# A gated layer kernel: product blocks laid in pairs and summed by one VectorE reduction per chunk, routing kept as a sign, the gate applied before o's scale

## What was changed

- The products are written in pairs: block 2i and 2i+1 of a chunk alternate element by element. `sum_terms` reduces the eight blocks of a chunk with one `tensor_reduce` over two axes into `z_sum` (the memory of `y_raw`). Four reductions replace three adds, and TensorE does one transpose for each chunk in place of four accumulating ones.
- The transposes of the sums stand after g's projection, where they stood before it.
- Routing: q and k are stored once as they are, and once times a sign (2u, u = +-0.5); the two columns replace the two 0/1 selections. A factor 1/2 in the score mask makes up for it. GpSimd writes the first copy straight into `qke`, with one instruction in place of two for the sine part; VectorE writes the second, `signed_copy`, in place of `expand`.
- VectorE multiplies o by the gate before o's power is ready, then by the power.
- ScalarE makes the gate and the copies of qe and ke before the last rounding of kv.

The diff (the import and a list of semaphore names left out):

```diff
...
@@ -114,8 +115,7 @@
         nmr2 = sb("nmr2", 1)
         z = sb("z", L)
         ad = sb("ad", RH)
-        u = sb("u", RH)
-        sel = sb("sel", 2, RH, RATIO)
+        u = sb("u", 2, RH)
         th = sb("th", RH)
         th1 = sb("th1", RH)
         rth1 = sb("rth1", RH)
@@ -142,14 +142,15 @@
         anti = z_terms[:, CH - 1, L:L + P]
         d_first = z_terms[:, CH - 1, L + P:L + P + 1]
 
+        y_raw = sb("y_raw", CH, P)
+        z_sum = y_raw
         yT_p = parts("yT", CH, P)
         qk_sb = sb("qk_sb", 2 * RH, HDK)
         rot_a = sb("rot_a", 2 * RH, HDK)
         rot_b = sb("rot_b", 2 * RH, HDK)
         v_sb = sb("v_sb", DV)
-        y_raw = sb("y_raw", CH, P)
         gate_sb = sb("gate_sb", DV)
-        qke = sb("qke", 2 * RH, RATIO * HDK)
+        qke = sb("qke", 2 * RH, HDK, RATIO)
         qeT = sb("qeT", CH, P)
         keT = sb("keT", CH, P)
         out_sb = sb("out_sb", 2, L)
...
@@ -284,15 +285,12 @@
                     ins = nc.tensor.transpose(dst[:, c * P:(c + 1) * P], src(c), ident)
                 ins.then_inc(last, 1)
 
-            def add_transposed(h1):
+            def transpose_sums(h1):
 
 
                 for c in range(CH):
-                    eng.wait_ge(sum_done[max(c, 1)], h1 + 1)
-                    for i in range(NROT):
-                        ins = nc.tensor.matmul(bank[2][:, c * P:(c + 1) * P], z_terms[:, c, i * ROW:(i + 1) * ROW], ident,
-                                               is_transpose=True, start=(c == 0 and i == 0), stop=(i == NROT - 1),
-                                               skip_group_check=True)
+                    eng.wait_ge(sum_done[c], h1 + 1)
+                    ins = nc.tensor.transpose(bank[2][:, c * P:(c + 1) * P], z_sum[:, c, :], ident)
                 ins.then_inc(xo_ps, 1)
 
             def conv(p, lc, h1):
@@ -442,7 +440,7 @@
                 if back:
                     eng.wait_ge(u_ready, h + 1)
                     eng.wait_ge(qk_copied, h + 1)
-                    nc.tensor.matmul(bank[6][:, 0:RH], rank, u[:, :], start=True, stop=True).then_inc(cnt_ps, 1)
+                    nc.tensor.matmul(bank[6][:, 0:RH], rank, u[:, 0, :], start=True, stop=True).then_inc(cnt_ps, 1)
                 if pre and h != -1:
                     eng.wait_ge(qn_ready, h + 3)
                     if front:
@@ -450,7 +448,7 @@
                     transpose4(bank[2], lambda c: qn[:, c * P:(c + 1) * P], qT_ps)
                 if back:
                     if can_wait(h):
-                        eng.wait_ge(o_normed, h)
+                        eng.wait_ge(o_gated, h)
                     project(bank[4], yT_p, w_all_p, V0, DV, v_ps, y_low, h + 1)
                 if tail:
                     eng.wait_ge(gated_ready, h)
@@ -461,25 +459,26 @@
                     transpose4(bank[7], lambda c: gated[:, c * P:(c + 1) * P], gatedT_ps)
                 if h == -1:
                     prepare_logit_weights()
+                if back:
+                    if can_wait(h):
+                        eng.wait_ge(mask_done[2], h)
+                    if h == 0:
+                        eng.wait_ge(g_low, 1)
+                    project(bank[5], yT_p, w_all_p, G0, DV, g_ps, y_low, h + 1)
                 if front:
                     if pre and h != -1:
                         eng.wait_ge(qx_ready, h + 3)
-                    add_transposed(h + 1)
+                    transpose_sums(h + 1)
                 if h == -1:
                     eng.wait_ge(qn_ready, h + 3)
                     transpose4(bank[0], lambda c: qn[:, c * P:(c + 1) * P], qT_ps)
                     prepare_value_weights()
                 if back:
-                    if can_wait(h):
-                        eng.wait_ge(mask_done[2], h)
-                    if h == 0:
-                        eng.wait_ge(g_low, 1)
-                    project(bank[5], yT_p, w_all_p, G0, DV, g_ps, y_low, h + 1)
                     eng.wait_ge(qke_ready, h + 1)
-                    transpose4(bank[3], lambda c: qke[:, 4 * c:4 * c + 4, :], qeT_ps)
+                    transpose4(bank[3], lambda c: qke[:, 4 * c:4 * c + 4, :, :], qeT_ps)
                     if tail:
                         eng.wait_ge(gatedT_ready, h)
-                    transpose4(bank[7], lambda c: qke[:, RH + 4 * c:RH + 4 * c + 4, :], keT_ps)
+                    transpose4(bank[7], lambda c: qke[:, RH + 4 * c:RH + 4 * c + 4, :, :], keT_ps)
                 if tail:
                     if h == 1:
                         eng.wait_ge(wout_low, 1)
@@ -591,7 +590,7 @@
                 if back:
                     eng.wait_ge(q_ps, h + 1)
                     if can_wait(h):
-                        eng.wait_ge(rot_prod, 3 * h)
+                        eng.wait_ge(rot_prod, 2 * h)
                     eng.activation(qk_sb[:, 0:RH, :], bank[3][:, 0:DK].rearrange("p (a n) -> p a n", n=HDK),
                                    ACT.Silu)
                     eng.wait_ge(logit_ps, h + 1)
@@ -646,14 +645,13 @@
                         eng.wait_ge(out_ps, h - 1)
                     eng.activation(gatedT_p[0][:, :, :], bank[7][:, :].rearrange("p (c n) -> p c n", c=CH), ACT.Copy
                                    ).then_inc(gatedT_high, 1)
+                if back:
+                    eng.wait_ge(g_ps, h + 1)
+                    if can_wait(h):
+                        eng.wait_ge(gated_ready, h)
+                    eng.activation(gate_sb[:, :], bank[5][:, :], ACT.Silu).then_inc(gate_ready, 1)
                 if pre and h != -1:
                     kv_round(p, 2, h + 2)
-                    kv_round(p, 3, h + 2)
-                if back:
-                    eng.wait_ge(g_ps, h + 1)
-                    if can_wait(h):
-                        eng.wait_ge(gated_ready, h)
-                    eng.activation(gate_sb[:, :], bank[5][:, :], ACT.Silu).then_inc(gate_ready, 1)
                 if back:
                     eng.wait_ge(qeT_ps, h + 1)
                     if can_wait(h):
@@ -664,6 +662,8 @@
                     eng.wait_ge(keT_ps, h + 1)
                     eng.activation(keT[:, :, :], bank[7][:, :].rearrange("p (c n) -> p c n", c=CH), ACT.Copy
                                    ).then_inc(keT_sb, 1)
+                if pre and h != -1:
+                    kv_round(p, 3, h + 2)
                 if front:
                     eng.wait_ge(rstd2_ready, h + 2)
                     eng.activation(nmr2[:, :], nmu2[:, :], ACT.Copy, scale=rstd2[:, 0:1]).then_inc(nmr2_ready, 1)
@@ -729,18 +729,21 @@
 
                     eng.wait_ge(qk_copied, h + 1)
                     if can_wait(h):
-                        eng.wait_ge(qke_ready, h)
+                        eng.wait_ge(rot_ready, h)
                     else:
                         eng.wait_ge(s_consts, 16)
                     eng.tensor_tensor(rot_a[:, :, :], qk_sb[:, :, :], view(const[:, C_COS:C_COS + 1], [[0, 2 * RH], [1, HDK]]),
                                       ALU.mult).then_inc(rot_prod, 1)
                     hf = HDK // 2
-                    for a in range(2):
-                        s = const[:, C_SIN + a * hf:C_SIN + a * hf + 1]
-                        eng.tensor_tensor(rot_b[:, :, a * hf:(a + 1) * hf], qk_sb[:, :, (1 - a) * hf:(2 - a) * hf],
-                                          view(s, [[0, 2 * RH], [1, hf]]), ALU.mult).then_inc(rot_prod, 1)
-                    eng.wait_ge(rot_prod, 3 * h + 3)
-                    eng.tensor_tensor(rot_a[:, :, :], rot_a[:, :, :], rot_b[:, :, :], ALU.add).then_inc(rot_ready, 1)
+                    sin = const[:, C_SIN:C_SIN + 1]
+                    eng.tensor_tensor(view(rot_b[:, 0, 0:1], [[HDK, 2 * RH], [hf, 2], [1, hf]]),
+                                      view(qk_sb[:, 0, hf:hf + 1], [[HDK, 2 * RH], [-hf, 2], [1, hf]]),
+                                      view(sin, [[0, 2 * RH], [hf, 2], [1, hf]]), ALU.mult).then_inc(rot_prod, 1)
+                    eng.wait_ge(rot_prod, 2 * h + 2)
+                    if can_wait(h):
+                        eng.wait_ge(keT_ps, h)
+                        eng.wait_ge(qeT_ps, h)
+                    eng.tensor_tensor(qke[:, :, :, 0], rot_a[:, :, :], rot_b[:, :, :], ALU.add).then_inc(rot_ready, 1)
                 if pre:
                     products(t, p, 2, h + 2)
                     products(t, p, 3, h + 2)
@@ -759,7 +762,7 @@
 
                 eng.wait_ge(s_taps_in, 32)
                 eng.tensor_tensor(taps[0:NH, P:P + 1], taps[0:NH, P:P + 1], d_tap[0:NH, :], ALU.add).then_inc(taps_d, 1)
-                eng.memset(u[:, :], 0.0).then_inc(taps_ready, 1)
+                eng.memset(u[:, :, :], 0.0).then_inc(taps_ready, 1)
 
             def split_taps_low():
 
@@ -825,35 +828,35 @@
                 if lc == 0:
                     eng.wait_ge(qx_ready, h1 + 1)
                     if can_wait(h1):
-                        eng.wait_ge(xo_ps, h1)
+                        eng.wait_ge(sum_done[CH - 1], h1)
                 q = qx[:, 1 - p, lc, 0:1]
```

(110 more changed lines are left out.)

## What the kernel has to compute

```python
# x, ctx: (16, 256, 512); per head of 8 rows (32 heads, B=16, L=512), k = v = ctx
def xattn(k, v, q, ssm_kernel, D):
    kv = einsum('bhil,bhjl->bijhl', k, v)
    y = irfft(rfft(kv, 2 * L) * rfft(ssm_kernel, 2 * L))[..., :L]     # causal convolution in l
    out = y + kv * D
    return einsum('bijhl,bhil->bjhl', out, q)                        # q = layernorm(x)

def ffn(x):                                    # H = 16, HDK = 16, HDV = 32, RATIO = 2
    x = silu(x_prev * conv_w[:, 0] + x * conv_w[:, 1])
    q, k, v, g = silu(x @ Wq), x @ Wk, x @ Wv, x @ Wg
    q, k = rotary(q), rotary(k)
    scores = softmax(einsum('bhld,hdr->bhlr', v, router_w))
    onehot = one_hot(argmax(scores), 2)
    norm = 1 / cumsum(onehot)                  # 0 where the count is 0
    q_exp = q * scores * onehot * norm         # 2 * HDK wide
    k_exp = k * onehot
    qk = tril(einsum('bhld,bhmd->bhlm', q_exp, k_exp) * HDK ** -0.5)
    o = einsum('bhlm,bhmd->bhld', qk, v)
    o = (o - mean(o)) / sqrt(var(o) + EPS)
    return (silu(g) * o) @ Wout

x = x + tanh(g_xattn) * xattn(ctx, ctx, layernorm(x))
x = x + tanh(g_ffn) * ffn(layernorm(x))
```

## Baseline

| | |
|---|---|
| median of 3 runs | 910.64 us (909.43 to 911.76) |
| the profiled execution's own time | 909.48 us |
| its span in the profile | 907.7 us |
| TensorE matmul busy | 863.7 us (95%) |
| TensorE weight load busy | 732.3 us (81%) |
| VectorE busy | 712.7 us (79%) |
| GpSimd busy | 725.8 us (80%) |
| ScalarE busy | 434.6 us (48%) |
| mean granted TensorE clock | 0.984 of full speed |
| chain that ended last | PE 88%, issue 4%, DVE 3%, POOL 2% |

### One profiled run, no edit

One profiled execution on the slowest core, in us unless ns is written; L12 is line 12 of the kernel. 1 busy time (PEld: TensorE's weight loads), 2 busy tenths in 40 slices (PEclk: granted clock), 3 DMA queues, 4 the chain that ended last, 5 costly groups with the idle time before them and its releaser, 6 DMA issues.

```text
span 907.7 us, 17997 instructions
## 1 busy us (share of the span) xinstructions
PE 863.7 (95%) x6592; PEld 732.3 (81%) x6592; DVE 712.7 (79%) x1521; ACT 434.6 (48%) x941; POOL 725.8 (80%) x611
## 2 busy tenths in 40 slices
PE   4889999999999999999999999999999999999974
PEld 3768888888888888888888888888888888888762
DVE  4788877787887778788777878877787897778741
ACT  3655455444545544454554544455454545544320
POOL 6779888899888889988888998888899888886331
PEclk9999999999999999999999999999999999999995
DMA  9310222211222221122222112222211222210000
GB/s 268 106 53 1 65 65 65 64 32 36 63 65 65 65 64 35 34 63 66 64 65 65 38 30 63 65 65 65 65 40 28 63 65 65 65 48 12 4 15 18
DMA packets 26679, 51.83 MB, mean 57 GB/s; under 512 B 3232, under 2 KB 4640, under 8 KB 26592
## 3 DMA queue, kind: packets, MB, share of 16 engines
q1 hardware_dynamic: 22320, 46.19, 19.1%
q10 hardware_dynamic: 4272, 4.48, 1.5%
HBM read 42.12 MB, written 8.55 MB: 56 GB/s over the span
## 4 chain that ended last, share of the span: by engine, by line
PE 88%; issue 4%; DVE 3%; POOL 2%; ACT 1%; DMA 1%; POOLq 0%; SPq 0%; ACTq 0%; DVEq 0%
PE bank L335 38%; PE bank L306 24%; PE bank L284 9%; PE bank L293 6%; PE bank L387 4%; PE bank L372 4%; PE bank L319 2%; PE bank L322 1%; DVE z_terms L844 1%; DMA z_terms<-in_L_xattn_D 1%; PE bank L445 0%; POOL kv L695 0%; POOL rstd L710 0%; POOLq L67 0%; POOL o_rstd L710 0%
## 5 line engine op out<-in xcount | busy, mean ns | idle before, releaser
L306 PE MATMUL bank<-kv_pair,toep 128*128 128x512 f32 x960 | 244.9, 401 | 1.3 <-DVE z_terms L835 1.3
L704 POOL TENSOR_TENSOR kv_pair<-kv,kv_pair 128x576 fp32r<-128x576 f32 x126 | 179.0, 1432 | 51.3 <-ACT kv_pair L537 51.3
L306 PEld LDWEIGHTS bank<-kv_pair,toep 128*128 128x128 f32 x960 | 175.0, 189 | 41.7 <-DVE z_terms L835 6.7
L695 POOL TENSOR_TENSOR kv<-kx 128x512 f32<-128x512 f32 x128 | 173.0, 1351 | 5.6 <-DMA kx<-in_ctx 3.9
L710 POOL TENSOR_TENSOR o_rstd<-o_ve,minus_half 128x16 f32<-128x16 f32 x32 | 93.1, 2908 | 83.5 <-DVE o_ve L921 83.5
L537 ACT ACTIVATE kv_pair<-kv 128x576 fp32r<-128x576 f32 x128 | 87.8, 687 | 106.8 <-POOL kv L698 105.9
L335 PE MATMUL bank<-w_all_high,yT_high 128*128 128x512 f32 (+2 forms) x512 | 120.9, 358 | 0.8 <-DVE gated L952 0.8
L844 DVE TENSOR_TENSOR z_terms<-z_terms 128x512 f32<-128x512 f32 (+1 forms) x96 | 116.6, 1240 | 0.0
L335 PE MATMUL bank<-w_all_low,yT_high 128*128 128x512 f32 (+2 forms) x512 | 112.6, 342 | 0.0
L1017 DVE SCALAR_TENSOR_TENSOR out_sb<-bank,gates,x 128x512 f32<-128x512 f32 x32 | 24.0, 751 | 106.0 <-PE bank L335 106.0
L335 PE MATMUL bank<-w_all_high,yT_low 128*128 128x512 f32 (+2 forms) x512 | 105.9, 339 | 0.0
(11 more groups left out here) (110 smaller groups left out, 1595.9 us busy)
## 6 DMA issues: line engine op xcount, KB each, us to landing
toep<-taps_dram SPq DMA_DIRECT2D x31, 512.0 KB, 7.1
kx<-in_ctx SPq DMA_DIRECT2D x32, 384.0 KB, 7.4
x_in<-in_x SPq DMA_DIRECT2D x32, 256.0 KB
out_x<-out_sb SPq DMA_DIRECT2D x32, 256.0 KB
wv_t<-in_L_ffn_Wv ACTq DMA_DIRECT2D x1, 1024.0 KB, 8.0
w_g<-in_L_ffn_Wg ACTq DMA_DIRECT2D x1, 1024.0 KB, 6.9
w_out<-in_L_ffn_Wout ACTq DMA_DIRECT2D x1, 1024.0 KB, 10.5
w_qk<-in_L_ffn_Wq ACTq DMA_DIRECT2D x1, 512.0 KB, 4.5
```

Source lines behind the costliest of these rows:

```text
L306: ins = nc.tensor.matmul(bank[lc % 2][:, :], toep[:, 1 - p, a, (lc - mc) * P:(lc - mc + 1) * P], kv_p[b][:, 1 - p, mc, 0:FULL], start=(mc ...
L695: eng.tensor_tensor(view(kv[:, c % 2, 0:FULL], [[ROW, NROT], [1, ROW]]), view(kx[:, p, c, 0:ROW], [[0, NROT], [1, ROW]]), view(kx[:, p, c, ...
L704: eng.tensor_tensor(kv_p[1][:, p, c, :], kv[:, c % 2, :], kv_p[0][:, p, c, :].bitcast(F32), ALU.subtract).then_inc(kv_ready[c], 1)
```

## Measured

Run time went down by 4.1%.

The changed kernel took 872.11 us (median of 4 runs, 871.78 to 873.5) against 910.03 us for the kernel before, a ratio of 0.9587 with a 95% interval of 0.9571 to 0.9603: 38 us faster. Its profiled span is 870.2 us, 37.5 us shorter than before.

The account below looks back on a forecast made before the run. The prediction took TensorE to bound the kernel: 910.6 us, minus 42 for the removed transposes, plus 6 given back, makes 875 us, with a range of 866 to 890.

Parts of the forecast that it names:

- The main cause: TensorE, sums' transposes: 12 of 16 leave each step, 1.31 us a step, 42 us over 32 steps.
- The place of the transposes: Sums' transposes behind g's projection on TensorE: sums complete near 456.3, transposes start near 456.9, so they hardly wait.
- VectorE's account: VectorE per step: adds of 3.66 us become reductions of 4.9, expansion of 1.56 becomes 0.7 to 1.1, two 0.18 selections go.
- The give-back: Steady step, z and VectorE's work before keT's transposes: about 0.2 us a step, 6 us in all, is lost again.
- a late z: z before its transposes on TensorE: its slack of 1.3 us was expected to be used up.
- tight work ahead of ke's transposes: Last VectorE pieces before keT's transposes: little slack, sharing with z a loss of about 0.2 us a step.
- The way to the other side: VectorE's strided-pair reductions at half rate, 2.3 us each, TensorE waits, about 940 us; chance of slower 0.04.

## Looking back

### Why the prediction was right, and where a term of it was off

The forecast was 875 us, and 872.11 us were measured, against 910.03 us for the kernel before. Point by point:

**The main cause: TensorE bounds the kernel, and 12 of its 16 transposes a step go.** The forecast was 1.31 us a step, from 1.75 us for sixteen on the chain of waits. That stage did fall from 1.75 to 0.44 us, and TensorE's busy time fell by 37.0 us while the span fell by 37.5. With the transposes put back to sixteen and all else as changed, the kernel took 910.46 us, a ratio of 0.9996 (0.9983 to 1.0009) to the kernel before. This shows that the transposes are the gain, and that the rest of the change brings no net gain by itself.

**The place of the transposes decides whether the gain is had.** The forecast saw the sums complete near 456.3 against transposes near 456.9 in its step, 0.6 us of slack. In a step of the changed kernel the last reduction ended at 442.2 and the transposes began at 442.77, the same 0.6 us. With them put back ahead of g's projection the changed kernel took 936.95 us and TensorE waited 58.5 us for the reductions; a shorter stage that begins before its data is ready only turns busy time into waiting. Four transposes in the old kernel (three of four blocks left out of the output) took 892.32 us at the old place, with 21.9 us of wait for the sums, and 874.81 us behind g's projection.

**VectorE's account was right in its first terms, and one term missed.** A reduction of 1024 elements was estimated at 1.22 us from one of 512 elements at 0.69 us; it took 1.204 us. The signed copy was put at 0.7 to 1.1 us and took 0.68 us. With the two selections gone, these groups came to 5.7 us less than before (reductions for adds +32.6 us, the copy for the expansion -27.2, selections and u -11.1), but VectorE's busy time rose by 19.5 us. The term that was not priced is the product of o with its scale. Before, VectorE scaled o out of PSUM (0.68 us) and then multiplied by the gate with both operands in SBUF (1.05 us on average); after, it applies the gate out of PSUM (0.68 us), and the scaling with both operands in SBUF takes 1.66 us on average, 0.61 us more a step, 19.5 us in 32. Small groups, most of them in the set-up, add 2.5 us, and VectorE's instructions overlapped each other by 3.2 us less. VectorE had that room, at 84% busy: between 110 and 810 us the profile of the changed kernel shows no wait of TensorE.

**The give-back had about the right size but lay elsewhere.** The forecast took 6 us off, 0.2 us a step, for a late z and for tight work ahead of ke's transposes. In a steady step the saving was 1.24 us, 0.07 us short of 1.31 and not 0.2. The tight place ahead of ke's transposes did give a little back: the eight transposes of q and k took 0.99 us for 0.87, and the first of ke's started at 443.55, right behind the VectorE instruction it needs (gatedT_low, 442.82 to 443.50). The late z gave nothing back: its 1.3 us of slack were expected to be used up, and 0.85 us were left. What else was lost came at the start, which the forecast did not look at. The first out_sb came at 94.2 us against 92.2 us, although the steps ahead of it had fewer transposes too. The timelines of the first head's sums show a part of it, first of the kernel before:

```profile
26.27 1.23 DVE L844 TENSOR_TENSOR z_terms<-z_terms 128x1024 f32<-128x1024 f32 x1
...
28.48 1.40 DVE L844 TENSOR_TENSOR z_terms<-z_terms 128x512 f32<-128x512 f32 x2
...
31.22 0.75 DVE L990 SCALAR_TENSOR_TENSOR x<-bank,gates,x_in 128x512 f32<-128x512 f32 x1 [1.20 <-PE bank L293]
```

and of the kernel after:

```profile
27.02 2.35 DVE L848 TENSOR_REDUCE y_raw<-z_terms 128x128 f32<-128x1024 f32 x2
...
30.35 2.33 DVE L848 TENSOR_REDUCE y_raw<-z_terms 128x128 f32<-128x1024 f32 x2
...
33.25 0.75 DVE L992 SCALAR_TENSOR_TENSOR x<-bank,gates,x_in 128x512 f32<-128x512 f32 x1 [0.44 <-PE bank L293]
```

In the first head there is no g projection to hide the sums behind. The first add took 1.23 us and the first two reductions take 2.35 us, the last two adds took 1.40 us together and the last two reductions take 2.33 us, and x2 comes 2.0 us later. TensorE's granted clock was lower as well in two stretches of the start. The windows 20 to 40 and 60 to 80 us, first of the kernel before (us, busy time of PE, PEld, DVE, ACT and POOL, then the clock, the DMA share and GB/s):

```profile
20.00:40.00 20.00, 18.20 (x120) 16.05 (x118) 15.00 (x24) 10.29 (x22) 15.77 (x14) 0.91 0.50 175
...
60.00:80.00 20.00, 19.03 (x154) 15.96 (x154) 16.33 (x39) 10.10 (x23) 16.06 (x12) 0.94 0.22 60
```

and of the kernel after:

```profile
20.00:40.00 20.00, 17.32 (x100) 15.52 (x100) 15.61 (x21) 8.90 (x17) 13.34 (x13) 0.74 0.55 190
...
60.00:80.00 20.00, 16.39 (x129) 13.58 (x130) 15.74 (x34) 8.81 (x18) 12.85 (x10) 0.74 0.19 60
```

In both windows TensorE was less busy than before, and the clock was 0.74 for 0.91 and 0.94. Such a value is a mean of the two levels, 2.4 GHz and 1.2 GHz: in the changed kernel the clock was at the lower one (0.50) from 30 to 37.5 us and from 62.5 to 70 us. Ahead of the second stretch, from 60 to 62.5 us, TensorE had been busy for 0.81 us of 2.5; the first began between 27.5 and 30 us, when TensorE had been busy for 5.8 of the first 20 us and without a break from 22.5 to 27.5 us.

The kernel with the old adds and four transposes behind g's projection (three of four blocks left out of the output, 874.81 us) helps to tell the two apart. Its first x2 and the same two windows:

```profile
31.02 0.75 DVE L988 SCALAR_TENSOR_TENSOR x<-bank,gates,x_in 128x512 f32<-128x512 f32 x1 [0.44 <-PE bank L292]
```

```profile
20.00:40.00 20.00, 18.62 (x110) 16.52 (x108) 15.76 (x25) 10.92 (x23) 15.99 (x14) 0.83 0.54 193
...
60.00:80.00 20.00, 18.27 (x139) 15.50 (x140) 15.51 (x37) 9.20 (x23) 15.21 (x12) 0.75 0.20 60
```

Its clock was nearly as low, yet its first x2 was not late and its first out_sb came at 91.8 us, 0.4 us ahead of the kernel before. The changed kernel is 2.2 us behind it at the first x2 and 2.4 us at the first out_sb. So the late x2 is enough to account for the 2.0 us. That the lower clock is why the fewer transposes saved only 0.4 us up to there is likely, but no run shows it by itself.

The end gave 4.8 us back in its last three steps, about 1.1 us more than three steady savings of 1.24 us. That the total came within 3 us of the forecast is thus in part luck: neither the loss at the start nor this gain at the end was in the sum.

**The way to the other side did not come.** The forecast's rival was a reduction over strided pairs at half rate, 2.3 us each. They took 1.194 to 1.219 us, all 128 of them.

### What to carry to other kernels

On a saturated engine, the price of what is removed can be read from the chain of waits, and it is gained only if the data of the shorter stage is complete when the stage begins: compare the producer's end with the new start, and if it is late, put independent work of the same engine ahead of it. Here the same 12 transposes, left out of the kernel before, were worth 18 us at the old place and 35 us behind one projection. Read the start-up apart from the steady step: where there is no such work, the slower producer is on the path.

### What the runs showed of the hardware

In these traces instructions of VectorE and GpSimd hold each other up where VectorE reads two operands from SBUF. In the kernel before, a GpSimd product of 64 elements took 1.30 us beside VectorE's expansion, and the next one 0.31 us:

```profile
429.15 1.56 DVE L853 TENSOR_TENSOR qke<-rot_a,sel 128x1024 f32<-128x1024 f32 x1
```

```profile
429.59 1.30 POOL L698 TENSOR_TENSOR kv<-kx 128x64 f32<-128x64 f32 x1
430.86 1.23 POOL L695 TENSOR_TENSOR kv<-kx 128x512 f32<-128x512 f32 x1
432.05 0.31 POOL L698 TENSOR_TENSOR kv<-kx 128x64 f32<-128x64 f32 x1
```

In the kernel after, it is VectorE that comes second. First GpSimd's timeline, then VectorE's:

```profile
434.44 1.55 POOL L735 TENSOR_TENSOR rot_a<-qk_sb,const 128x512 f32<-128x512 f32 x1
435.95 1.77 POOL L739 TENSOR_TENSOR rot_b<-qk_sb,const 128x512 f32<-128x512 f32 x1
```

```profile
434.85 1.69 DVE L953 TENSOR_TENSOR gated<-gated,o_rstd 128x512 f32<-128x512 f32 x1
436.46 2.33 DVE L848 TENSOR_REDUCE y_raw<-z_terms 128x128 f32<-128x1024 f32 x2
```

o's scaling starts at 434.85, during the first GpSimd product, and ends at 436.54, 0.55 us after that product ended, while the second, begun at 435.95, takes 1.77 us. The shortest of the 32 scalings took 0.69 us. The Trainium skill, page "SBUF — State Buffer", section "SBUF: two separate sides", describes a port pair that a VectorE instruction with two SBUF inputs and a GpSimd instruction that reads SBUF take in turns, whole instructions at a time. By that rule the second of the two waits for the first, and the starts and ends above agree.

The reductions have one input and did not stretch: between 1.194 and 1.219 us, whether GpSimd worked beside them or not. The adds that they replace, with two inputs in SBUF, did: an add of 512 elements took 1.22 us on average in the kernel before, as much as a reduction of 1024, and 0.68 us at the shortest, near the end (849.82 us), where GpSimd had run out of work. Three adds and an expansion with two SBUF inputs gave way to them and to a signed copy, and with that GpSimd's small kv product fell from 552 to 335 ns on average and its large one from 1351 to 1254 ns; GpSimd lost 82 us of busy time. That was free room here, since with sixteen transposes put back it brought no time.

From 512 elements at 0.686 us (contiguous rows of 32, o's variance) and 1024 at 1.204 us (four pairs at a stride), a reduction costs 0.52 us for another 512, an estimate of about one element a nanosecond in each partition if the two layouts run at one rate. The Trainium skill, page "VectorE: DVE Perf Modes", section "The perf-mode tier table", lists tensor_reduce as having only its base rate whatever the type and place of its operand. The two times fit that, but no run here reduced the same number of elements in two layouts.
